# Two extra products a step in the lone recurrence, router logits in one batch, a later low part, earlier splits, and tables written in the destination's order

## What was changed

`lstm_warm_pe` adds two products of 384 bf16 columns to each LSTM step in a beat without expert products; they write a part of the bank of the next group of four steps, and nobody reads them. Layer 0's router takes chunks 1 to 7 as one batch ahead of the beats, in bank 6, where it took chunk 1 and then chunks 2 to 7 within them. In beats without an LSTM step VectorE makes the low part of the hidden tile (`hidden_lo_dve`) after the gate product instead of before it. A chunk's split comes four beats ahead of its use, not two. The copies of the position-bias tables read PSUM in a stride and write the destination in its own order, where they read in order and wrote in a stride.

```diff
@@ -1539,13 +1539,13 @@
         ar = lambda *s, dt=F32: self.area(c, list(s), dt)
-        R = self.rt = {"pr": ar(128, 24, 8)}
+        R = self.rt = {"pr": ar(128, 28, 8)}
         c[1] = 256
         self.wraw = [ar(128, 768) for _ in range(4)]
-        R["f1"], R["f2"] = ar(128, 24, 8), ar(128, 24, 8)
+        R["f1"], R["f2"] = ar(128, 28, 8), ar(128, 28, 8)
         c[1] = 8752
-        R["mk"] = ar(128, 24, 8)
-        R |= {x: ar(128, 24) for x in ("m1", "m2", "q1")}
+        R["mk"] = ar(128, 28, 8)
+        R |= {x: ar(128, 28) for x in ("m1", "m2", "q1")}
         self.wdr = [self.nc.dram_tensor(f"wdr{i}", [8, 512], F32, kind="Internal").ap() for i in range(2)]
@@ -1587,11 +1587,11 @@
 
-        return [] if not li and u > 2 else range(2, 8) if not li and u == 2 else [u]
+        return [] if not li and u > 1 else range(1, 8) if not li and u == 1 else [u]
 
...
 
-        o = 0 if li or u < 2 else 4 * (u - 2)
+        o = 0 if li or u < 1 else 4 * (u - 1)
         return slice(o, o + 4)
@@ -1747,6 +1747,12 @@
 
+    def lstm_warm_pe(self, e, t):
+
+        B = self.lstm_banks(t // 4 + 1)[1]
+        for _ in range(2):
+            mm(e, B[:, 128:512].rearrange("p (a c) -> p a c", a=3), self.identb[:], bc(self.identb[:], 1, 3), False, True)
+
     def lstm_gates_act(self, e, li, t):
@@ -1779,23 +1785,25 @@
 
+    def route_bank(self, li, u):
+
+        return self.bank[7 if li or u < 1 else 6]
+
     def route_logits_pe(self, e, li, u):
-
-        first = u if li or u < 2 else 2
         if li:
             e.wait_ge(*self.at("l.pool", "h", 1, 16 * u + 15))
-        if u == first:
+        if li or u == 0:
             self.bank7(e, "m.dve", "pr", li, u)
-        for i in range(4):
-            o = 32 * (u - first) + 8 * i
-            for q in range(4):
-                last = mm(e, self.bank[7][32 * q:32 * q + 32, o:o + 8], self.G[:, :, 16 * u + 4 * i + q], self.rw[li][:],
-                          o == 0, True)
-        if li or u < 2 or u == 7:
-            last.then_inc(*self.inc("m.pe", "lg", li, first))
+        B = self.route_bank(li, u)
+        for x, v in enumerate(self.route_units(li, u)):
+            for i in range(4):
+                o = 32 * x + 8 * i
+                for q in range(4):
+                    last = mm(e, B[32 * q:32 * q + 32, o:o + 8], self.G[:, :, 16 * v + 4 * i + q], self.rw[li][:], o == 0, True)
+        last.then_inc(*self.inc("m.pe", "lg", li, u))
 
     def route_turn_pe(self, e, li, u):
-        e.wait_ge(*self.at("m.dve", "W", li, u if li or u < 2 else 2))
+        e.wait_ge(*self.at("m.dve", "W", li, u if li else min(u, 1)))
         self.bank7(e, "m.act", "WT", li, u)
@@ -1829,7 +1837,7 @@
         k = len(self.route_units(li, u)) * 4
-        P = self.bank[7][:, 0:8 * k].rearrange("p (i x) -> p i x", x=8)
+        P = self.route_bank(li, u)[:, 0:8 * k].rearrange("p (i x) -> p i x", x=8)
         e.wait_ge(*at("m.pe", "lg", li, u))
@@ -1929,13 +1937,16 @@
             self.route_logits_pe(e, 0, 0)
+            self.route_logits_pe(e, 0, 1)
             self.route_turn_pe(e, 0, 0)
...
                 self.lstm_step_pe(e, li, t)
+                if k is None and not 0 <= beat - MIX_K[li] - 3 < 16 * E:
+                    self.lstm_warm_pe(e, t)
             for u in range(1 - li, 8):
-                if beat == (self.route_beat(li, u) if li or u < 2 else 10 + u):
+                if li and beat == self.route_beat(li, u):
                     self.route_logits_pe(e, li, u)
@@ -1962,6 +1973,8 @@
                     e.wait_ge(*at("m.dve", "x", li, u - 1))
+                elif d == 0 and li == 0:
+                    e.wait_ge(*at("m.dve", "pr", 0, 1))
                 e.wait_ge(*at("m.dve", "h", li, d))
@@ -1995,15 +2008,14 @@
             self.route_turn_act(e, 0, 0)
+            self.route_exp_act(e, 0, 1)
         prep = self.aprep_act(e) if li == 0 else iter(())
...
                 r = self.route_beat(li, u)
-                if beat == r + 1 and not li and u < 3:
-                    self.route_exp_act(e, li, u)
-                elif beat == r + ROUTE_TURN - 3 and self.route_units(li, u):
+                if beat == r + ROUTE_TURN - 3 and self.route_units(li, u):
                     self.route_tanh_act(e, li, u)
@@ -2026,8 +2038,8 @@
                     self.weight_hi_act(e, 0, x + 2).then_inc(*inc("m.act", "w", 0, x + 2))
-            u = (beat + 2 - MIX_K[li]) // (2 * E)
-            if (beat + 2 - MIX_K[li]) % (2 * E) == 0 and 1 - li <= u < 8:
+            u = (beat + 4 - MIX_K[li]) // (2 * E)
+            if (beat + 4 - MIX_K[li]) % (2 * E) == 0 and 1 - li <= u < 8:
                 self.unit_split_act(e, li, u)
@@ -2040,6 +2052,14 @@
             pass
+
+    def hidden_lo_dve(self, e, li, beat):
+        j = beat - MIX_K[li] - 1
+        if 0 <= j < 16 * (8 + li):
+            hr = self.hr[j % 4]
+            e.wait_ge(*self.at("m.act", "h", li, j))
+            e.tensor_tensor(hr[1][:], self.hh[j % 4], hr[0][:].bitcast(F32), ALU.subtract).then_inc(
+                *self.inc("m.dve", "h", li, j))
 
@@ -2054,6 +2074,7 @@
                 pass
+            self.route_max_dve(e, 0, 1)
             self.lstm_prep_dve(e, 0)
@@ -2063,11 +2084,8 @@
                 self.weight_lo(e, x, slice(384 * h, 384 * h + 384)).then_inc(*inc("m.dve", "w", 1, x, h))
-            j = beat - MIX_K[li] - 1
-            if 0 <= j < 16 * E:
-                hr = self.hr[j % 4]
-                e.wait_ge(*at("m.act", "h", li, j))
-                e.tensor_tensor(hr[1][:], self.hh[j % 4], hr[0][:].bitcast(F32), ALU.subtract).then_inc(*inc("m.dve", "h", li, j))
+            if not self.alone(li, k):
+                self.hidden_lo_dve(e, li, beat)
             if k is not None:
@@ -2077,7 +2095,11 @@
                     e.tensor_tensor(src, self.sg[i], self.Wb[n % 4], ALU.mult).then_inc(*inc("m.dve", "pu", li, k))
+                    if self.alone(li, k):
+                        self.hidden_lo_dve(e, li, beat)
                     e.wait_ge(*at("m.dve", "pu", li, k))
+                elif self.alone(li, k):
+                    self.hidden_lo_dve(e, li, beat)
                 e.wait_ge(*at("m.pe", "U", li, k))
@@ -2093,10 +2115,11 @@
                 e.tensor_tensor(self.tokens(self.ot) if li else Xu, Xu, O, ALU.add).then_inc(*inc("m.dve", "x", li, u))
-            for u in range(1 - li, 8 if li else 3):
+            for u in range(1 - li, 8 if li else 2):
                 r = beat - self.route_beat(li, u)
                 if r == 0:
-                    self.route_max_dve(e, li, u)
+                    if li:
+                        self.route_max_dve(e, li, u)
                     top, weight = self.route_top_dve(e, li, u), self.route_weight_dve(e, li, u)
@@ -2207,8 +2230,8 @@
             e.wait_ge(*at("aprep.pe", "b", g))
-            d = (self.bT if g < 4 else self.bS)[:, :, 32 * (g % 4):32 * (g % 4) + 32].rearrange("p h q -> p q h")
-            act(e, d, B[:].rearrange("p (q h) -> p q h", h=16), ACT.Copy).then_inc(*inc("aprep.act", "b", g))
+            d = (self.bT if g < 4 else self.bS)[:, :, 32 * (g % 4):32 * (g % 4) + 32]
+            act(e, d, B[:].rearrange("p (q h) -> p h q", h=16), ACT.Copy).then_inc(*inc("aprep.act", "b", g))
             yield
```

## What the kernel has to compute

```python
# layer 0: a GRU and a Mamba block, then a windowed attention c feeding experts
x = x + experts0(c, x)             # 8 experts, router softmax, top 2, silu(gate) * up, down
# layer 1
g = lstm(x, cond, Wx, Wh, b)       # 128 steps in a row, hidden 128, 32 sequences
x = x + attention(g, rel_bias)     # 16 heads of 8, bias = rel_bias[bucket(k - q)]
g = lstm2(x, cond, ...)
x = x + experts1(g)                # 8 routed experts (softmax, top 2) and a shared one

def lstm_step(h, c, xw_t):
    i, f, o, g = split(xw_t + h @ Wh, 4)
    c = sigmoid(f) * c + sigmoid(i) * tanh(g)
    return sigmoid(o) * tanh(c), c
```

## Where the time went without the edit

| what | value |
|---|---|
| median of three runs | 2336.12 us |
| the profiled execution: its own time, its span | 2334.57 us, 2332.8 us |
| busy: PE, DVE, ACT | 88%, 74%, 43% of the span |
| mean granted clock of TensorE | 0.918 |
| layer 0: first low part of a hidden tile, first LSTM cell | 1109.1 us, 1191.3 us |
| a layer-0 LSTM step alone at clock 1.00 (1516.24 to 1517.98) | 1.74 us; its 32 small products 0.45 us |
| a layer-1 LSTM step alone at clock 0.50 (1858.71 to 1860.69) | 1.98 us; its 32 small products 0.66 us |
| two steps with an f32 table copy (1532.03 to 1536.03), with a bf16 one (1544.07 to 1549.47) | 4.00 us, 5.40 us |
| layer-0 beats with logits (1143.12 to 1146.52), without (1137.11 to 1139.83) | 3.40 us, 2.72 us; the logits block about 1.0 us |
| TensorE waiting for VectorE's split of a chunk (gr), 2205 to 2315 us | 3.3 us in 2 waits |

### Profiler output for the unedited kernel

One profiled execution on the slowest core, in us unless ns is written; L12 is line 12 of the kernel. 1 busy time (PEld: TensorE's weight loads), 2 busy tenths in 40 slices (PEclk: granted clock), 3 DMA queues, 4 the chain that ended last, 5 costly groups with the idle time before them and its releaser, 6 DMA issues.

```text
span 2332.8 us, 74201 instructions
## 1 busy us (share of the span) xinstructions
PE 2041.6 (88%) x31577; PEld 1339.9 (57%) x31577; DVE 1716.2 (74%) x3831; ACT 1014.6 (43%) x2833; POOL 458.8 (20%) x793
## 2 busy tenths in 40 slices
PE   7888889898868888896889999966999799999987
PEld 5555544444446555463666677654666567777755
DVE  3444489999847878786888888825989568888876
ACT  2333245665542122121545555543554445555543
POOL 2211000000001433434012122244331111221100
PEclk9999799999879979887999999957999689999998
DMA  2000000000010000001211111006552211111111
GB/s 59 4 4 4 1 1 1 1 1 1 1 38 16 2 3 3 2 3 43 75 43 43 43 43 48 29 11 130 110 106 53 63 38 52 43 43 43 47 46 28
DMA packets 76084, 77.36 MB, mean 33 GB/s; under 512 B 15756, under 2 KB 57060, under 8 KB 74180
## 3 DMA queue, kind: packets, MB, share of 16 engines
q1 hardware_dynamic: 71848, 70.11, 12.1%
q10 hardware_dynamic: 3904, 2.49, 0.4%
HBM read 60.09 MB, written 11.82 MB: 31 GB/s over the span
## 4 chain that ended last, share of the span: by engine, by line
PE 24%; DVE 19%; ACT 7%; issue 5%; ACTq 1%; POOL 1%; SPq 1%; DMA 1%; DVEq 0%; POOLq 0%
PE B L85 23%; DVE work L2079 5%; DVE work L2083 3%; ACT hr L103 3%; DVE work L107 2%; DVE hr L2070 2%; ACT ltc L103 2%; ACT catt L103 1%; ACTq L2361 1%; DVE lth L107 1%; DVE lpq L107 1%; DVE gr L1903 1%; DVE lh L107 1%; DVE work L1471 0%; ACT lth L103 0%
## 5 line engine op out<-in xcount | busy, mean ns | idle before, releaser
L85 PE MATMUL B<-gr,wres 128*128 128x512 f32 x1248 | 362.1, 417 | 22.7 <-DVE work L107 10.7
L2124 POOL COPY G<-lh 128x32 f32<-128x32 f32 x256 | 148.2, 579 | 711.3 <-DVE lh L107 711.3
L103 ACT ACTIVATE work<-B 128x512 f32<-128x512 f32 (+5 forms) x460 | 234.5, 526 | 122.4 <-PE B L85 65.8
L85 PE MATMUL B<-work 128*128 128x128 bf16 (+3 forms) x1408 | 258.8, 311 | 19.1 <-ACT work L103 7.0
L85 PEld LDWEIGHTS B<-gr,wres 128*128 128x128 f32 x1248 | 214.6, 191 | 96.7 <-DVE work L107 38.8
L103 ACT ACTIVATE hr<-work 128x512 fp32r<-128x512 f32 x272 | 172.9, 636 | 186.0 <-DVE work L107 103.4
L85 PEld LDWEIGHTS B<-work 128*128 128x128 bf16 (+2 forms) x1408 | 140.8, 126 | 138.6 <-issue 78.3
L2070 DVE TENSOR_TENSOR hr<-work,hr 128x512 fp32r<-128x512 f32 x272 | 186.7, 686 | 44.2 <-ACT hr L103 44.0
L2079 DVE TENSOR_TENSOR work<-work 128x512 f32<-128x512 f32 x256 | 182.1, 711 | 7.8 <-ACT work L103 7.8
L107 DVE SCALAR_TENSOR_TENSOR work<-work,cw 128x512 f32<-128x512 f32 x240 | 179.2, 747 | 5.9
L85 PE MATMUL B<-hr,wres 128*128 128x512 f32 x624 | 178.2, 394 | 2.1 <-DVE hr L2070 2.1
(11 more groups left out here) (254 smaller groups left out, 3854.0 us busy)
## 6 DMA issues: line engine op xcount, KB each, us to landing
work<-wdr SPq DMA_DIRECT2D x128, 256.0 KB, 3.2
scr<-catt SPq DMA_DIRECT2D x144, 64.0 KB, 2.8
work<-scr SPq DMA_DIRECT2D x16, 384.0 KB
work<-scr SPq DMA_DIRECT2D x16, 192.0 KB
catt<-in_L_ffn_ew SPq DMA_DIRECT2D x24, 128.0 KB, 2.2
work<-scr SPq DMA_DIRECT2D x16, 128.0 KB
out<-work SPq DMA_DIRECT2D x32, 64.0 KB, 2.1
work<-in_x ACTq DMA_DIRECT2D x2, 512.0 KB, 5.4
```

The lines of the kernel that those rows point to most:

```text
L85: return e.matmul(out, lhsT, rhs, start=start, stop=stop, skip_group_check=True)
L103: return e.activation(out, in_, func, bias=bias, scale=scale)
L2124: e.tensor_copy(self.G[:, :, t], self.lh[:, t % 4, :]).then_inc(*inc("l.pool", "h", li, t))
```

## Forecast, written ahead of the run

The prediction took VectorE's loop with ScalarE to bound lone expert beats, then TensorE at 2.55 us. Its terms (10, 4, 4, 6, 6 and 1 us) summed to 31 us, taken as 28: 2308 us, range 2297 to 2323.

## Measured

Run time went down by 2.3%.

The kernel after takes 2282.84 us (median of four runs, 2276.11 to 2287.53) against 2336.05 us before: a ratio of 0.9765, 95% interval 0.9735 to 0.9796, or 53 us less. The prediction was 2308 us, range 2297 to 2323. The direction was right; the gain is nearly double the 28 us forecast.

A forecast was written before the change was run, and what follows sets the result against it.

The forecast's parts named there:

- The loop: Lone experts: VectorE's low part, gate and hidden products, then ScalarE's hr set the 2.71 us beat; gate product fills ScalarE's time.
- The new bound: Lone experts: TensorE's three groups of 0.85 us bound a beat at 2.55 us; 0.16 us a beat, 10 us.
- The earlier split: Lone experts: splitting a chunk two beats earlier takes most of the waits for it, about 4 us with layer 0.
- The router in one batch: Layer 0's lone experts: logits leave six beats that take 3.4 us instead of 2.7; 4 us.
- The tables: Attention's tables: ScalarE's chain waits behind large copies; at about 1 us each copy, 6 us go.
- The two unread products: Lone recurrence: they fill TensorE, clock rises from 0.50 for most of some 48 steps; 6 us, plus 1 at borders.
- The stronger rival: Lone recurrence: clock stays 0.50, products cost 0.6 us a step, 29 us; expert loop gains nothing; 2351 us; slower chance 0.02.

## Review

### Why the prediction was right in direction and wrong in size

**The main cause.** The change gained 53 us (2336.05 to 2282.84 us), most of it from the place of one VectorE operation, the low part of the hidden tile, in beats without a recurrence. With that place alone put back the kernel took 2322.14 us, 39 us more; with that edit alone in the kernel before it took 2306.44 us, a ratio of 0.9867 to that kernel. Ahead of the gate product the low part waits for ScalarE's rounded copy, and that copy waits for VectorE's last product: the two engines took turns, 2.72 us a beat. Behind the gate product it finds the copy done, and the beat falls to 2.04 us in layer 1.

**The loop, right.** The prediction named this loop and said that the gate product would fill ScalarE's time. With the old place put back VectorE waited 25.5 us for the copy in 96 us of layer 1's lone experts, with the new place 3.8 us in 83 us.

**The new bound, wrong: the step that failed most.** The prediction took TensorE's floor as three blocks of 0.85 us, 2.55 us a beat, so 0.16 us of gain a beat and 10 us in all. The blocks overlap: each next one starts 0.68 us after the last, and a beat of nine products takes 2.04 us with TensorE never idle. Even the kernel before had beats of 1.99 us, at layer 1's shared expert, which needs no gate product. The gain is 0.68 us a beat, and the term is worth 29 us in the kernel before and 37 us in the kernel after (profiles, from the first split to the end; 2.2 of the 37 are a fall of the clock elsewhere) where 10 us were forecast. The Trainium skill, page "TensorE: Matmul & The Clock Gate", section "Wait — 56ns, not 53.3ns?", states 215.7 ns from start to start for 512 columns at full clock; nine of them would be an estimate of 1.94 us, and the 1.99 to 2.04 us of the traces nearly agree.

**The earlier split, wrong.** It was forecast at 4 us, from 3.3 us in which TensorE waited for the split of a chunk. The waits did go: with the split put back they are 2.2 us in layer 1 and 1.2 us in layer 0, and with the early split there are none. But the time did not follow. With the split put back and the rest kept, the kernel is 0.4 us shorter from the first split to the end: layer 1's lone experts lose 1.4 us, and the stretch ahead of them, where experts and recurrence overlap, gains 2.5 us. A part of the waits belonged to the loop as well: with the low part moved alone in the kernel before, one of the two waits of layer 1 fell from 1.30 to 0.22 us, and the other stayed (1.95 and 2.02 us).

**The router in one batch, undersized.** 4 us were forecast, for logits that leave TensorE's queue. With the old router put back alone the kernel took 2290.31 us, 9.0 us more from the first split to the end, and 11 us more in layer 0's lone experts. The prediction left out ScalarE's table loads, and the two long beats that they make are 6.1 us of the 11: an exponential among the experts' gates takes two loads of 1.28 us and holds VectorE for 2.2 us. The Trainium skill, page "ScalarE: Activation LUTs", section "What ACT_TABLE_LOAD costs", gives about 1283 ns for a load, and the traces agree; it adds a drain of about 1380 ns, which no load here shows, as the operation ahead ends 0.02 us before the load and the next one starts 1.30 us after the load's start.

**The tables, right alone and undersized together.** 6 us were forecast with copies of about 1 us; the copies take 595 and 614 ns. With the new order and without the unread products the tail of layer 0's recurrence took 44.6 us instead of 50.4 before, 5.8 us less. With the strided writes put back and the products kept it took 51.3 us instead of 41.2, 10.1 us more. The forecast treated tables and clock as separate terms, and they are not: with the slow copies the clock fell to 0.72 and then 0.50 in the tail, in spite of the products.

**The two unread products, about right, with a wrong step in it.** The forecast was 7 us; without them the kernel took 2288.86 us, and from the first split to the end 5.2 us more. With them the clock is 0.98 in layer 1's lone recurrence and without them 0.50, as the prediction said. It took a step at the half clock as 1.95 us, near the one of 1.98 us in its table (1858.71 to 1860.69), and gave the full clock 0.2 us a step. That one is among steps of 1.98 to 1.99 us that take as long at clock 1.00 after the change; a plain step falls from 1.89 to 1.75 us, 0.14 us.

**The stronger rival, wrong.** The prediction's worst case was a clock that stays at 0.50, so that the products cost 0.6 us a step. The clock rose. Its price shows only in places: where it fell for 6.8 us at the start of the tail in two other profiles (the low part put back, the router put back), three steps took 2.33 to 2.72 us with the products against 1.89 to 2.08 us without.

Attention takes 264.1 us after the change and 260.5 before. Five profiles with the unread products lie between 262.1 and 264.1 us and three without them between 260.5 and 262.5 us; the two ranges overlap, so whether the products have a part in it is open. Where experts and recurrence overlap the prediction expected nothing, and both stretches took 1.0 us more. The terms don't add up exactly either. Undone one by one the five parts give 61 us, and together 51.3 us from the first split to the end: they overlap, and the place of the low part alone is worth 29 us in the kernel before and 37 in the kernel after.

### What to carry to other kernels

Where two engines take turns on one tile, look for an operation of the waiting engine that needs nothing from the other, and put it ahead of the wait; here that took 0.68 us off each beat of 2.72 us. When you size the new bound, take the distance between starts of the same block in a stretch where that engine never idles, not the sum of the durations, because pipelined blocks overlap. A wait that goes is not a gain by itself: with the earlier split 3.4 us of waits went and the time stayed. Price the clock together with whatever leaves TensorE idle, as the slow copies and the unread products here: each changed what the other was worth.

### What the runs showed of the hardware

- ScalarE's copy of 128x512 from PSUM costs nothing more for reading in a stride of 16 elements (595 and 614 ns, where a plain copy of that size takes about 0.6 us), but writing in a stride costs 1078 ns in f32 and 2452 ns in bf16.
- A VectorE operation shown as 0.69 us starts the next one 0.61 us later, and three TensorE products shown as 0.84 us let the next block start after 0.68 us.
- In the tail with fast tables the two unread products held the clock at full and the step at 1.75 us in two profiles, and after a fall of 6.8 us in two others; in the same tail with slow copies they don't hold it, and then they are only more work (51.3 us against 50.4 before).
